# Area attention with layer norm on one core: second square and second affine step put two tiles later, maxima transposed behind the fourth score, value tiles regrouped

**Profiler page.** One profiled execution on the slowest core, in us unless ns is written; L12 is line 12 of the kernel. 1 busy time (PEld: TensorE's weight loads), 2 busy tenths in 40 slices (PEclk: granted clock), 3 DMA queues, 4 the chain that ended last, 5 costly groups with the idle time before them and its releaser, 6 DMA issues.

```text
span 4231.6 us, 62442 instructions
## 1 busy us (share of the span) xinstructions
PE 4131.3 (98%) x23200; PEld 2379.5 (56%) x23200; DVE 3307.9 (78%) x3333; ACT 2709.2 (64%) x4868; POOL 3839.7 (91%) x1865
## 2 busy tenths in 40 slices
PE   8999999999999999999999999999999999999997
PEld 5555555555555555555555555555555555555552
DVE  6777887777887788877778877878777788778774
ACT  4666666666666666666666666666666666666664
POOL 3999999999999999999999999999999999999996
PEclk8999999999999999999999999999999999999997
DMA  5323334323343233343332432333432324323321
GB/s 168 81 71 71 80 86 101 84 73 87 77 101 96 71 71 82 85 100 91 81 76 74 100 96 72 70 84 83 116 89 70 77 70 101 96 75 70 82 71 45
DMA packets 173198, 356.57 MB, mean 84 GB/s; under 512 B 32992, under 2 KB 72032, under 8 KB 172896
## 3 DMA queue, kind: packets, MB, share of 16 engines
q1 hardware_dynamic: 172896, 352.58, 34.1%
HBM read 77.21 MB, written 38.27 MB: 27 GB/s over the span
## 4 chain that ended last, share of the span: by engine, by line
PE 81%; DVE 9%; POOL 3%; ACT 3%; issue 2%; DMA 0%; SPq 0%; POOLq 0%; ACTq 0%; DVEq 0%
PE ps_s L674 22%; PE ps_o L702 20%; PE ps_m L689 18%; PE ps_x L767 7%; PE ps_x L748 5%; DVE row_neg L643 5%; POOL sums L446 3%; PE ps_x L778 3%; ACT probs L523 2%; DVE y L624 2%; PE ps_x L726 1%; PE ps_x L732 1%; PE ps_x L756 1%; DVE parts L560 1%; DVE inv_sum L591 1%
## 5 line engine op out<-in xcount | busy, mean ns | idle before, releaser
L446 POOL TENSOR_TENSOR sums<-sums,probs 128x1024 f32<-128x1024 f32 x1280 | 3037.4, 2412 | 107.6 <-ACT probs L523 105.3
L523 ACT ACTIVATE probs<-ps_s 128x512 f32<-128x512 f32 x4096 | 2285.8, 598 | 1237.4 <-PE ps_s L674 1227.8
L643 DVE TENSOR_REDUCE row_neg<-ps_m 128x1 f32<-128x1024 f32 x2048 | 2439.1, 1213 | 727.5 <-PE ps_m L689 723.3
L674 PE MATMUL ps_s<-q_stack,k_stack 98*128 98x512 f32 x4096 | 1581.8, 443 | 50.4 <-ACT probs L523 42.1
L674 PEld LDWEIGHTS ps_s<-q_stack,k_stack 98*128 98x128 f32 x4096 | 732.7, 188 | 778.8 <-issue 355.7
L689 PE MATMUL ps_m<-k_stack,q_stack 96*128 96x512 f32 x4096 | 1136.2, 398 | 6.1 <-DVE row_neg L643 3.2
L702 PE MATMUL ps_o<-probs,v 128*32 128x512 f32 x8192 | 993.0, 603 | 0.0
L446 POOL TENSOR_TENSOR sums<-probs 128x512 f32<-128x512 f32 x512 | 738.1, 1472 | 244.8 <-ACT probs L523 244.7
L689 PEld LDWEIGHTS ps_m<-k_stack,q_stack 96*128 96x128 f32 x4096 | 773.4, 190 | 193.3 <-DVE row_neg L643 28.1
L702 PEld LDWEIGHTS ps_o<-probs,v 128*32 128x32 f32 x8192 | 214.6, 109 | 447.6 <-issue 406.1
L748 PE MATMUL ps_x<-attn,wo 128*128 128x512 f32 x500 | 253.5, 598 | 0.8 <-DVE attn L595 0.8
(11 more groups left out here) (102 smaller groups left out, 2074.1 us busy)
## 6 DMA issues: line engine op xcount, KB each, us to landing
q_stack<-parts SPq DMA_DIRECT2D x256, 256.0 KB, 4.1
k_stack<-parts SPq DMA_DIRECT2D x256, 256.0 KB, 4.4
scratch<-in_x SPq DMA_DIRECT2D x32, 1024.0 KB, 5.7
q_stack<-parts SPq DMA_DIRECT2D x256, 128.0 KB, 4.4
k_stack<-parts SPq DMA_DIRECT2D x256, 128.0 KB, 4.0
y<-in_x SPq DMA_DIRECT2D x32, 1024.0 KB, 5.0
scratch<-stat_q SPq DMA_DIRECT2D x256, 128.0 KB, 2.7
out_y<-y SPq DMA_DIRECT2D x32, 1024.0 KB, 6.9
```

What stands on the lines that cost most here:

```text
L446: pool.tensor_tensor(acc, first, probs[:, u % PRING, cols], ALU.add).then_inc(summed, 1)
L523: act.activation(probs[:, u % PRING, j * HALF:(j + 1) * HALF], ps_s[:, j % 2, :], ACT.Exp, scale=SCALE).then_inc(exp_done, 1)
L643: dve.tensor_reduce(row_neg[:, step % 2, c:c + 1], ps_m[:, c % 2, :], mybir.AxisListType.X, ALU.max, negate=True).then_inc(chunk_maxed, 1)
L674: pe.matmul(ps_s[:, j % 2, :], k_stack[0:ROWS, s // 2, j, t * P:(t + 1) * P], q_stack[0:ROWS, s // 2, s % 2, j, :], start=True, stop=True) ...
```

**Timings so far.**

| what | value |
|---|---|
| time, median of three runs | 4237.46 us |
| profiled execution: time, span | 4233.46 us, 4231.6 us |
| granted TensorE clock, mean of the core | 0.99 |
| busy: TensorE, GpSimd, VectorE, ScalarE | 4131.3, 3839.7, 3307.9, 2709.2 us |
| chain that ended last: TensorE, VectorE, GpSimd, ScalarE | 81%, 9%, 3%, 3% |
| ScalarE waits for the centring (L624), for the scaling (L627) | 70.6 us in 32 waits, 68.6 us in 32 waits |
| TensorE idle before scores (L674), ended by an exponential | 42.1 us in 85 waits |
| GpSimd idle, ended by an exponential | 350.0 us in 192 waits |
| transpose of the maxima (L783) | 127 of 274 ns |
| value tiles out of the bank (L477), two tiles, one tile | 0.60 us, 0.38 us |

**Reference program.**

```python
qkv = jnp.einsum('balc,adc->bald', xa, W_in) + b_in[None, :, None, :]
...
scores = jnp.einsum('balhd,bamhd->bahlm', q * scale, k)
attn = jax.nn.softmax(scores, axis=-1)
o = jnp.einsum('bahlm,bamhd->balhd', attn, v).reshape(b, A, L, c)
o = jnp.einsum('balc,adc->bald', o, W_out) + b_out[None, :, None, :]
y = o + xa
mu = jnp.mean(y, axis=-1, keepdims=True)
var = jnp.mean((y - mu) ** 2, axis=-1, keepdims=True)
y = (y - mu) * jax.lax.rsqrt(var + EPS) * gamma + beta
```

**Patch.** The second half's square goes from behind slot 9 to behind slot 11, and the variance's matmuls from slot 11 to slot 13. The second half's affine step goes from behind slot 25 to behind slot 27. The value projection of slot 18 gets two tiles in place of one, that of slot 22 one in place of two. In slots 5, 13, 21 and 29 TensorE transposes the maxima behind score 3 and no longer between the maxima and score 2; ScalarE copies them behind exponential 2 (before: 1), and VectorE subtracts behind the second reduction (before: the first). In slots 13 and 21 ScalarE takes the value tiles out of the bank behind exponential 1, no longer ahead of exponential 0.

```diff
-    (9, END, "rowsum", 0, CUR), (10, END, "qk", 1, NEXT), (11, END, "var", 0, LAST), (12, END, "v", (1, 2), NEXT),
-    (13, MID, "maxrow", 2, CUR), (14, END, "qk", 2, NEXT), (16, END, "qk", 3, NEXT),
-    (17, END, "rowsum", 1, CUR), (18, END, "v", (3, 1), NEXT), (20, END, "v", (4, 2), NEXT),
-    (21, MID, "maxrow", 3, CUR), (22, END, "v", (6, 2), NEXT), (24, END, "qk", 4, NEXT),
+    (9, END, "rowsum", 0, CUR), (10, END, "qk", 1, NEXT), (12, END, "v", (1, 2), NEXT),
+    (13, MID, "maxrow", 2, CUR), (13, END, "var", 0, LAST), (14, END, "qk", 2, NEXT), (16, END, "qk", 3, NEXT),
+    (17, END, "rowsum", 1, CUR), (18, END, "v", (3, 2), NEXT), (20, END, "v", (5, 2), NEXT),
+    (21, MID, "maxrow", 3, CUR), (22, END, "v", (7, 1), NEXT), (24, END, "qk", 4, NEXT),
...
-EARLY = [slot - 1 for slot, where, _, _, _ in FILL if where == MID]
+EARLY = [slot - 1 for slot, where, _, _, _ in FILL if where == MID and (slot - 1, END, "v") not in [f[:3] for f in FILL]]
...
-CENTRE, SQUARES = {(8, 2): (0,), (9, 2): (1,)}, {(9, 4): (0, 1)}
+CENTRE, SQUARES = {(8, 2): (0,), (9, 2): (1,)}, {(9, 4): (0,), (11, 4): (1,)}
...
-RESCALE, AFFINE = {(24, 2): (0,), (25, 2): (1,)}, {(25, 4): (0, 1)}
+RESCALE, AFFINE = {(24, 2): (0,), (25, 2): (1,)}, {(25, 4): (0,), (27, 4): (1,)}
...
-                    if kind == "maxrow" and (u, place) == (slot, 2 if where == MID else 0):
+                    if kind == "maxrow" and (u, place) == (slot, 3 if where == MID else 0):
...
-                    if kind == "maxrow" and (u, place) == (slot, 1 if where == MID else 0):
+                    if kind == "maxrow" and (u, place) == (slot, 2 if where == MID else 0):
...
-                    users(turn, u, MID)
                     if CUR in turn.has:
                         scores(p, u, 2)
...
                     else:
+                        users(turn, u, MID)
                         for b in (u - 3, u - 2):
```

**Forecast.** TensorE was taken to bound the kernel, with time won only where it stalls. Halves 51 us and value tiles 8 us, the rest even, sum to 59 us less; with some kept back, 4182 us, range 4163 to 4212 us.

**Effect.** Run time went down by 1.3%.

The changed kernel takes 4178.22 us (median of four runs, 4177.27 to 4179.36) against 4235.24 us for the kernel before on the same chip: 57.0 us less, ratio 0.9865 with a 95% interval of 0.9847 to 0.9882. TensorE's clock is the same (0.99).

The account below looks back on a forecast made before the run.

Parts of the forecast that it names:

- the halves' term: Slots 10 and 26: moving the second square and affine step wins about 1.65 us a pair, 51 us over 31 pairs.
- scores 3: Slots 10 and 26: score 3 comes late too, for which 0.2 us was added over both.
- The gap two slots later: Two slots later data are ready and ScalarE has a gap behind its exponentials, so the moved halves should fit; no size.
- The rival by which they would stall slots 12 and 28 instead: Moved halves stall slots 12 and 28, transposes block value matmuls about 0.6 us: adds 37 us, 4275 us; slower 0.04.
- The variance's matmuls only move: The variance's matmuls were said only to move; no cost or gain was given.
- The value tiles: Slots 18, 19 and 22: two tiles cover the late maxima matmuls, slot 22 has less trouble; 0.25 us a pair, 8 us.
- its own two figures for these matmuls: Slot 19's four maxima matmuls take 1.47 us, against some 1.09 us elsewhere.
- The maxima and the value tiles' place: Slots 13 and 21: exponential 0 no longer waits for value tiles, but the transpose now waits; taken as even.
- The feared wait of the transposes in slots 13 and 21: Transposes wait in TensorE's queue until value tiles have left; in the rival each blocks the value matmuls about 0.6 us.
- GpSimd, of which it was said that it has room: The prediction said that POOL has room; no size was given.
- some 4 kept back for small waits: From the sum of 59 us less, some was kept back for new small waits, giving 4182 us.

**Why the prediction was right.**

**The main cause.** The kernel became 57 us faster (4178.2 against 4235.2 us) mainly because ScalarE, which takes its instructions in program order, no longer starts the layer norm's second square and second affine step just as it should take the exponentials that TensorE needs. A turn handles one pair in 32 slots, each with four score matmuls and their exponentials; score 2 needs exponential 0 out of its bank. Before, ScalarE waited 2.1 us for VectorE's centring and 1.9 us for its scaling of the second half in each pair (70.6 and 68.6 us in all), and these waits ended as the scores of slots 10 and 26 were there. The square (1.06 us) or affine step (1.25 us) then ran first, and score 2 waited for exponential 0. With the second square, the second affine step and the variance's matmuls moved alone the kernel took 4185.0 us, 50 us less. With only the square's wait taken away and both squares left in place it took 4213.2 us (22 us less), with only the affine step's wait taken away 4206.4 us (26 us less); the two together make 48 us. So it is the late start that the wait brings, and not ScalarE's load at that place; nor is it the idle time, since ScalarE idles 2.09 us there after the change too, for the scores. The Trainium skill (Perfetto Trace Analysis, "Tensor Engine Instruction (MATMUL, LD_WEIGHTS)") calls ScalarE's and VectorE's queues strictly first in, first out. The trace fits that: exponential 0 of slot 10 started 1.52 us behind its score, after the square that stood ahead of it, and in the plain slot 14 it started 0.54 us behind.

**The size of the halves' term.** The prediction said 1.65 us a pair: 0.65 in slot 10, 0.80 in slot 26, and 0.2 for scores 3. Slots 10 and 26 fell by 0.75 and 0.90 us, which is the same 1.65. Slots 11 and 13, between which the variance's matmuls moved, took 0.08 us more together; slot 27 took 0.02 us more with the halves alone and 0.08 with the whole change. A turn with this part alone is 1.54 us shorter (129.17 to 127.63).

**The gap two slots later.** It was forecast that the moved halves would fit into ScalarE's gap behind slots 11 and 27. They do, narrowly: the square ends 0.44 us and the affine step 0.26 us ahead of the exponential that follows. The rival by which they would stall slots 12 and 28 instead has fallen: slot 12 took 3.39 us before and 3.40 after, slot 28 3.37 and 3.38.

**"The variance's matmuls only move".** That holds within 0.08 us a pair, but it was too light: left in slot 11, they wait for the moved square, and the kernel then took 4194.6 us and not 4185.0. Without their move some 8 to 12 us of the gain would have been lost (0.26 us a turn; 38 us gained where 50 are gained with it).

**The value tiles.** These are the parts of the next pair's value projection that fill TensorE's slots; slot 18, behind a row sum, had one and now has two, slot 22 the other way round. 0.25 us a pair (8 us) was forecast. Regrouped alone they gave 14 us (4221.4 us) and 0.43 us a turn. The reason held: the single tile behind the row sum won 0.72 us in its slot and lost 0.69 us in the next, by the rows 0.32 of it to spread scores and 0.37 to maxima matmuls of 1.47 us in place of 1.10, where VectorE was late. Behind slot 22 only the 0.32 us is lost. The forecast of 0.25 was less than its own two figures for these matmuls gave (1.47 less 1.09 is 0.38).

**The maxima and the value tiles' place.** Taken as even, and even alone: 4235.7 us, ratio 1.0004 (0.9995 to 1.0013). The feared wait of the transposes in slots 13 and 21 is there, but small: in the trace after, their weight loads wait 62 times for the value tiles to leave, 18.8 us in all, 0.30 us each. The slots are hardly longer for it: slot 21 took 4.12 us before and 4.13 after, and with this part alone slot 13 stays at 4.12. The small cost, 0.05 us each, is in slots 4 and 5 and in slots 28 and 29, where no value tiles stand in between. GpSimd, of which it was said that it has room, is 92% busy after the change and has no share of the chain that ended last.

**The sum.** 1.65 + 0.25 = 1.90 us a pair, 59 us, less some 4 kept back for small waits, gave 4182 us; the time was 4178.2. That it came so close is in part luck: by the turns the three parts are worth 1.54, 0.43 and -0.11 us, so a halves' term that was somewhat large, a value term that was too small and a small cost taken as nothing cancel to 1.86. The whole change's turn is also 1.86 us shorter once the one turn that waited for a transfer is left out, so nothing was lost in putting the parts together. In the times themselves, 50, 14 and 0 us make 64 against 57, within the interval of about 50 to 65 us.

**What to carry to other kernels.**

On an engine that works in program order, look at when an instruction can start and what stands behind it, and not only at how long it runs: a 1.1 us square that waited 2 us started just as the exponentials that fed TensorE were due, while two squares without the wait cost nothing. Whether a shorter square at the old place would have served as well was not run. Put such an instruction one gap later, when its input is long ready, and move what reads it as well, or part of the stall goes to the reader (4194.6 against 4185.0 us here). In a kernel whose main engine is 98% busy, measure its stalls from start to start of equal slots: the idle time ahead of the stalled matmuls showed 34 and all idle time 41 of the 54.5 us by which the profiled span fell. Such lengths also price the parts of a change more finely than the times do (1.54 + 0.43 - 0.11 = 1.86 us a turn, as measured for the whole).

**What the runs showed that was not expected.**

Less work in a slot can win almost nothing: the single value tile behind the row sum made slot 18 0.72 us shorter (2.68 against 3.40) and slot 19 0.69 us longer (4.55 against 3.86), since ScalarE's four exponentials in a row (0.32 us) and VectorE's late maxima (0.37 us) then set the pace, as the rows read. The same tile in slot 22 cost only the 0.32 us in the next slot. And a wait of only 0.17 us that the trace showed ahead of the variance's matmuls, left in slot 11 behind the moved square, stood for 0.37 us in slots 10 to 13 and 0.26 us in the whole turn, again because a stall of TensorE shows only in part as idle time.
